# First maxima by matmuls over all 128 rows, with a zero-padded copy of the queries, and their inputs loaded earlier and in portions

## The chip, the cores and the metric

The kernel runs on one core of a Trainium2 chip. Its time is the device time of one execution in microseconds, the median of several runs. TensorE (PE) has a clock of two levels, 1.2 and 2.4 GHz; the profile gives the share that was granted, so that 0.50 is 1.2 GHz and 1.00 is 2.4 GHz.

## The reference

One layer of a vision transformer on 4 images of 56 x 56 = 3136 tokens, hidden size 192, 12 heads of 16:

```python
h = tokens(x)                                    # patches @ W + b + position embedding
q, k, v = heads(layernorm(h) @ W{q,k,v}.T + b{q,k,v})
scores = q @ k.T / 4 + chebyshev_bias(alphas)    # the bias has 6 terms for each head
h = h + softmax(scores) @ v
h = h + quantised_ffn(layernorm(h))              # rounded weights and activations, gelu
```

## The kernel before

Three stages follow each other: `token_phase`, `attention_phase`, `ffn_phase`. The change lies in the first, and in the names of the loading functions that the second calls too.

**Units.** `token_phase` runs over 28 units (`UNITS`) of 448 tokens, seven (`TILES`) for each image. In each unit TensorE makes the tokens (`front`, L292), turns the normalised tokens round (`turn`, L317 and L318), and makes queries and keys (L360, L362) and values (`values`, L327, L329), all in fp32. VectorE (DVE) adds the position embedding, takes mean and variance, normalises, and with ScalarE (ACT) and GpSimd (POOL) splits each product into three bf16 parts (high, middle, low). SyncE (SP) loads the input of a unit two units ahead (`load`), and stores its results to HBM (`store`).

**Keys and queries in halves.** The scores are bf16 matmuls over rows in which several products of parts are stacked: 3 x 16 rows of a head's parts and 16 rows of bias functions make 64 rows. A head's rows stand in partitions 0 to 63 or 64 to 127 (`e` is 0 or 1) of the tiles `A` (queries) and `B` (keys), with two heads side by side (`r`) and two sets of products (`s`). `A[0]` and `B[0]` are for the first group of four heads.

**First maxima.** A row's maximum is needed before its exponentials. The attention stage makes the maxima of each group of heads while it works on the group before. Those of the first group of the first image have no such place. They are made in `token_phase`, as soon as the first seven units are stored: 700 tiles of 128 queries x 448 keys. TensorE makes one with one matmul (L339) into one of two PSUM banks, and VectorE reduces it to one column (`reduce_max`, L471). The tiles come in pairs, `e` = 0 and then 1. `slot_tiles` deals the pairs out over 20 slots in each of the units from `FROM` = `TILES + 2` = 9 to 27, so that a slot has a pair or none; on TensorE each slot stands between two fp32 matmuls, and on VectorE between the steps of its other work:

```python
at = slice(e * HALF_ROWS, e * HALF_ROWS + MAX_ROWS)      # 63 rows: 0 to 62, or 64 to 126
pe_.wait_ge(s_read, t + 1)
nc.tensor.matmul(s_ps[:, t % 2, 0:TILE], A[0][at, r, 0, ...], B[0][at, r, 0, ...], ...)
```

**Bias functions.** In units 0 to 6 `bias(t)` makes one tile of the bias functions each (L303), which is split into parts like the products; in unit 7 it makes the constants of 25 chunks (L309, matmuls over 6 rows).

**Loads for the maxima.** SP runs its program in order. At the end of its unit 7 it issues 24 loads of `A[0]` and `B[0]` (`load_qk`, L106) and 24 of bias rows (`load_bias`, L82, L88, L91), and then goes on to unit 8, whose first step loads the input of unit 10. TensorE waits for all of these at the start of unit 9. The other sets and `A[1]`, `B[1]` are loaded in units 9, 11 and 13.

Of the kernel before, what the change touches and what calls it, by code (L numbers as in the profile page):

```python
# [73 lines left out]

def load_bias(eng, A, B, g_d, kb_d, g, loaded):

    of_group = slice(g * GROUP, (g + 1) * GROUP)
    for e in range(2):
        for s in range(SETS):
            row = e * HALF_ROWS + QK_ROWS  # L80
            for pa, _, a0, n in BIAS_ROWS[s]:
                eng.dma_start(A[row:row + n, :, s, 0:TOKENS],  # L82
                              g_d[pa, :, :].rearrange("(a h) t -> a h t", h=HEADS)[a0:a0 + n, of_group, :]
                              .rearrange("a (r e) t -> e a r t", e=2)[e]).then_inc(loaded, 16)
                row += n
            at, p0, p1 = CONST_ROWS[s]
            at += e * HALF_ROWS
            eng.dma_start(A[at:at + p1 - p0, :, s, 0:TOKENS],  # L88
                          g_d[p0:p1, of_group, :].rearrange("p (r e) t -> e p r t", e=2)[e]).then_inc(loaded, 16)
            for r in range(PAIRS):  # L90
# [4 lines left out]
BIAS_LOADS = 16 * 2 * (sum(len(r) for r in BIAS_ROWS) + SETS + SETS * PAIRS)  # L95


def load_qk(eng, A, B, qk_d, g, s, n, units, loaded):

    pa, pb = PARTS[s][n]  # L100
    for t, part, base in ((A, pa, 0), (B, pb, HIDDEN)):
        m, lo = divmod(base + g * GROUP * HEAD_DIM, 128)
        for r in range(PAIRS):
            for e in range(2):
                row, at = lo + (2 * r + e) * HEAD_DIM, e * HALF_ROWS + n * HEAD_DIM
                eng.dma_start(t[at:at + HEAD_DIM, r, s, 0:TOKENS].rearrange("d (u t) -> d u t", t=TILE),  # L106
                              qk_d[units, row:row + HEAD_DIM, m, part, :].rearrange("u d t -> d u t")).then_inc(loaded, 16)

# [15 lines left out]
def token_phase(nc, pat, wt, pe, wqk, wv, bias_r, alphas, key_rows, h_d, qk_d, v_d, g_d, kb_d, A, B, V0, row_max, neg_const):  # L124

    MAXES = CHUNKS * GROUP * TILES
    FROM = TILES + 2
    SLOTS = 20
    K1 = HIDDEN - 128
    with ExitStack() as ctx:  # L130
# [54 lines left out]
        v_out = [[sem(f"t_v_out{c}{p}") for p in range(2)] for c in range(2)]  # L185
        cleared, scores_in, bias0_in, rest_in = sem("t_cleared"), sem("t_scores_in"), sem("t_bias0_in"), sem("t_rest_in")
        const_ready, const_zero, const_copied = (sem("t_" + n) for n in ("const_ready", "const_zero", "const_copied"))
# [26 lines left out]
        def _(sp):  # L214
# [36 lines left out]
            for u in range(UNITS):  # L251
                if u + 2 < UNITS:
                    load(u + 2)
                store(u)
                if u == TILES - 1:
                    sp.wait_ge(kb_cast, 1)
                    sp.dma_start(kb_d, kb_b).then_inc(consts_out, 16)
                    sp.wait_ge(g_done, TILES)
                    sp.dma_start(g_d.rearrange("s r t -> r s t"), g_parts).then_inc(consts_out, 16)
                if u == TILES:  # L260
                    batch_stored(qk_out, QK_TILES)
                    for n in range(len(PARTS[0])):
# [4 lines left out]
                if u == TILES + 2:  # L267
                    for n in range(len(PARTS[0])):
                        load_qk(sp, A[0], B[0], qk_d, 0, 1, n, slice(0, TILES), rest_in)
                    load_bias(sp, A[1], B[1], g_d, kb_d, 1, rest_in)  # L270
                if u == TILES + 4:
                    for n in range(len(PARTS[0])):
                        load_qk(sp, A[1], B[1], qk_d, 1, 0, n, slice(0, TILES), rest_in)
                if u == TILES + 6:
                    for n in range(len(PARTS[0])):
                        load_qk(sp, A[1], B[1], qk_d, 1, 1, n, slice(0, TILES), rest_in)
# [6 lines left out]
            sp.wait_ge(rest_in, QK_LOADS // SETS * (2 * SETS - 1) + BIAS_LOADS + 32)  # L283

        @block.tensor
        def _(pe_):
# [11 lines left out]

            def bias(t):

                if t < TILES:
# [3 lines left out]
                elif t == TILES:  # L305
                    pe_.wait_ge(g_left, TILES)
# [84 lines left out]
        def _(dve):  # L391
# [7 lines left out]

            def bias(t):  # L400
                if t < TILES:
# [5 lines left out]
                elif t == TILES:  # L407
                    dve.wait_ge(const_ready, 1)
# [112 lines left out]
        def _(act):  # L521
# [28 lines left out]
            def body(u):  # L550
# [7 lines left out]
                if u < TILES:  # L558
                    bias_hi(u)
                split_hi(u, 0)  # L560
# [5 lines left out]
                split_mid(u, 1)  # L566
                if u < TILES:
                    bias_mid(u)
                split_mid(u, 2)
# [11 lines left out]
        @block.gpsimd  # L581
        def _(pool):
            for u in range(UNITS):
                for m in range(QK_TILES):
                    pool.wait_ge(mid_done, QK_TILES * u + (m + 1))
                    nc.gpsimd.tensor_tensor(parts[:, u % 2, m, LO, :], rest[:, u % 2 * QK_TILES + m, :], parts[:, u % 2, m, MID, :],  # L586
                                            ALU.subtract).then_inc(lo_done, 1)
                    if m == 1 and u < TILES:
                        pool.wait_ge(g_mid, u + 1)
                        nc.gpsimd.tensor_tensor(g_parts[:, LO, u * TILE:(u + 1) * TILE], g_rest[:, u % 2, :],  # L590
                                                g_parts[:, MID, u * TILE:(u + 1) * TILE], ALU.subtract).then_inc(g_done, 1)


def attention_phase(nc, ident_d, qk_d, v_d, g_d, kb_d, ctx_d, A01, B01, V0, row_max, neg_const):
# [27 lines left out]
    with ExitStack() as ctx:  # L622
# [66 lines left out]
        def _(sp):  # L689
# [6 lines left out]
            def load(b, g):  # L696
                for s in range(SETS):
                    for n in range(len(PARTS[0])):
                        load_qk(sp, A[g], B[g], qk_d, g, s, n, bass.ds(b * TILES, TILES), qk_in[g])

            load_bias(sp, A[2], B[2], g_d, kb_d, 2, bias_in)
            load_values(sp, V[1], v_d, 1, 0, v_in[1])

# [32 lines left out]
        def _(pe):  # L736
# [52 lines left out]
            def body(b, g, n, left):  # L789
# [4 lines left out]
                for it in range(TILES):  # L794
                    for k in range(CHUNKS):
# [9 lines left out]
                        if last and left == 2 and k == 0:  # L805
                            pe.wait_ge(qk_in[nng], (after(b, g) + int(nng == 2)) * QK_LOADS)
                            if nng == 2:
                                pe.wait_ge(bias_in, BIAS_LOADS)
                        if last and left and k == TURN // PER_STEP:
# [655 lines left out]
```

## Time and profile before

| | |
|---|---|
| median of 3 runs | 5844.01 us (5836.37 to 5850.09) |
| profiled execution | 5835.33 us, its span 5833.6 us |
| busy, share of the span | PE 95%, DVE 87%, ACT 69%, POOL 3% |
| mean granted TensorE clock | 0.919 |
| token stage | from 0 to about 831 us of the span |
| attention stage | from 831 to about 5434 us |
| feed-forward stage | from 5434 us to the end |

Busy shares are over the whole span. Within the token stage they differ from unit to unit: units 0 to 8 have no maxima and follow each other at 10 to 20 us, units 9 to 27 have some 37 tiles each and take about 35 us.

### The profile page before, as it was taken

What the parts mean: (1) busy time and instruction counts of PE and PEld (TensorE: products, weight loads), DVE (VectorE), ACT (ScalarE), POOL (GpSimd) and SP (SyncE); (2) the same over time, 40 slices, a digit from 0 to 9 for tenths busy, and PEclk for the clock granted to TensorE, in tenths of its full rate; (3) what the DMA queues carried; (4) which work ended last, traced back from release to release, by engine and by line L of the source; (5) the groups of instructions that cost most, each with busy time, mean ns of one, the idle gap of its engine ahead of it and who ended that gap; (6) DMA issues with size and microseconds to landing.
All of it is one profiled execution on the core that took longest, in us unless ns stands there. A gap on an engine that the chain in (4) does not pass through costs nothing. (4 is left out here: it accounts for less than half of the span.)

```text
span 5833.6 us, 130713 instructions
## 1 busy us (share of the span) xinstructions
PE 5564.2 (95%) x44912; PEld 2258.2 (39%) x44912; DVE 5053.3 (87%) x9694; ACT 4035.8 (69%) x4877; POOL 195.3 (3%) x151
## 2 busy tenths in 40 slices
PE   8899999999999999999999999999999999999566
PEld 5333323444444344444443444444443333311344
DVE  4677789999999999999999999999999999600588
ACT  3111117878778778787787887878878878899377
POOL 2000000000000000000000000000000000000321
PEclk9555559999999999999999999999999999999878
DMA  6531232030030020300301203003021000000611
GB/s 169 118 88 61 64 65 34 6 44 7 7 44 7 8 44 6 44 7 7 44 7 21 30 7 46 5 7 45 5 34 18 4 7 6 6 6 6 202 38 40
DMA packets 193553, 205.97 MB, mean 35 GB/s; under 512 B 57250, under 2 KB 171365, under 8 KB 192869
## 3 DMA queue, kind: packets, MB, share of 16 engines
q1 hardware_dynamic: 189352, 188.15, 15.4%
q10 hardware_dynamic: 3584, 9.64, 0.6%
q8 instruction: 384, 6.29, 0.5%
q14 instruction: 233, 1.90, 0.1%
HBM read 117.87 MB, written 79.23 MB: 34 GB/s over the span
## 5 line engine op out<-in xcount | busy, mean ns | idle before, releaser
L851 ACT ACTIVATE P<-st_ps 128x896 f32<-128x896 f32 x4200 | 3623.5, 915 | 908.3 <-PE st_ps L757 905.1
L877 DVE TENSOR_REDUCE tile_max<-s_ps 128x1 f32<-128x512 f32 (+1 forms) x7700 | 4124.7, 615 | 71.9 <-PE s_ps L752 69.6
L757 PE MATMUL st_ps<-A,B 64*128 64x448 bf16 x16800 | 2115.3, 350 | 18.1 <-issue 2.4
L766 PE MATMUL o_ps<-P,V 128*17 128x448 f32 x16800 | 1988.4, 545 | 4.4 <-ACT P L851 4.4
L752 PE MATMUL s_ps<-B,A 63*128 63x512 bf16 (+1 forms) x7700 | 1652.6, 358 | 36.4 <-DVE tile_max L877 24.5
L757 PEld LDWEIGHTS st_ps<-A,B 64*128 64x128 bf16 x16800 | 1079.3, 94 | 485.7 <-ACT P L851 285.2
L752 PEld LDWEIGHTS s_ps<-B,A 63*128 63x128 bf16 x7700 | 547.7, 93 | 1674.2 <-DVE tile_max L877 1468.4
L471 DVE TENSOR_REDUCE tile_max<-s_ps 128x1 f32<-128x448 f32 x700 | 404.1, 619 | 193.8 <-PE s_ps L339 191.3
L766 PEld LDWEIGHTS o_ps<-P,V 128*17 128x17 f32 x16800 | 278.1, 95 | 666.3 <-issue 649.7
L1111 DVE RECIPROCAL rec<-c_ps 112x48 f32<-112x48 f32 x28 | 12.4, 444 | 408.9 <-PE c_ps L1054 407.9
L533 ACT CAST parts<-qk_ps 128x448 bf16<-128x448 f32 x84 | 44.7, 532 | 336.3 <-PE qk_ps L362 336.3
L339 PE MATMUL s_ps<-B,A 63*128 63x448 bf16 x700 | 250.0, 551 | 2.7 <-DVE tile_max L471 2.7
L1199 POOL TENSOR_TENSOR h<-h,att 112x768 f32 (+1 forms) x28 | 50.6, 1808 | 4684.3 <-DVE att L1115 4657.9
L1237 PE MATMUL f_ps<-xqt,w1t 96*128 96x448 bf16 x336 | 93.3, 406 | 76.0 <-ACT act_sb L1335 71.8
L339 PEld LDWEIGHTS s_ps<-B,A 63*128 63x128 bf16 x700 | 53.2, 101 | 287.0 <-DVE tile_max L471 261.7
L360 PE MATMUL qk_ps<-xt,wqk_sb 128*128 128x448 f32 x168 | 137.1, 914 | 0.7 <-DVE rest L462 0.7
L1335 ACT ACTIVATE act_sb<-f_ps,b,s 128x448 f32<-128x448 f32 x168 | 107.8, 726 | 43.2 <-DVE hc L1308 42.9
L362 PE MATMUL qk_ps<-xt,wqk_sb 65*128 65x448 f32 x168 | 134.5, 899 | 0.0
L292 PE MATMUL tok_xt_ps<-wt_sb,pat_sb 65*112 65x192 f32 x224 | 86.6, 512 | 42.0 <-DMA pe_sb<-in_pe 33.4
L1054 PE MATMUL c_ps<-ident_f,cx 128*112 128x128 f32 x336 | 55.5, 330 | 61.0 <-DMA cx<-ctx_scratch 56.9
L586 POOL TENSOR_TENSOR parts<-rest,parts 128x448 bf16<-128x448 f32 x84 | 87.0, 1037 | 725.2 <-ACT parts L529 725.2
L573 ACT COPY v_sb<-v_ps 112x768 f32<-112x768 f32 x28 | 22.3, 798 | 104.4 <-PE v_ps L329 104.4
(122 smaller groups left out, 1703.4 us busy)
## 6 DMA issues: line engine op xcount, KB each, us to landing
qk_scratch<-parts SPq DMA_DIRECT2D x84, 336.0 KB, 2.2
A<-qk_scratch SPq DMA_DIRECT2D x288, 98.0 KB, 6.6
B<-qk_scratch SPq DMA_DIRECT2D x288, 98.0 KB, 7.4
ctx_scratch<-ctx_sb SPq DMA_DIRECT2D x84, 224.0 KB, 2.0
cx<-ctx_scratch SPq DMA_DIRECT2D x28, 672.0 KB, 5.2
v_scratch<-v_sb SPq DMA_DIRECT2D x28, 357.0 KB, 4.1
V<-v_scratch SPq DMA_DIRECT2D x12, 816.0 KB, 14.2
pe_sb<-in_pe SPq DMA_DIRECT2D x28, 336.0 KB, 4.7
```

The costliest lines, as they stand in the source:

```text
L339: nc.tensor.matmul(s_ps[:, t % 2, 0:TILE], A[0][at, r, 0, k * CHUNK:(k + 1) * CHUNK], B[0][at, r, 0, m * TILE:(m + 1) * TILE], start=True, ...
L360: nc.tensor.matmul(qk_ps[:, bank, 0:TILE], wqk_sb[:, 0, m * 128:(m + 1) * 128], xt[:, p, 0, :], start=True, stop=False)
L362: nc.tensor.matmul(qk_ps[:, bank, 0:TILE], wqk_sb[0:K1 + 1, 1, m * 128:(m + 1) * 128], xt[0:K1 + 1, p, 1, :], start=False, stop=True).then ...
L471: nc.vector.reduce_max(tile_max[:, t:t + 1], s_ps[:, t % 2, 0:TILE], axis=AX.X).then_inc(s_read, 1)
L586: nc.gpsimd.tensor_tensor(parts[:, u % 2, m, LO, :], rest[:, u % 2 * QK_TILES + m, :], parts[:, u % 2, m, MID, :], ALU.subtract).then_inc( ...
L752: nc.tensor.matmul(s_ps[:, bank(g, place(t)), 0:width], A[g][at, r, 0, k * CHUNK:(k + 1) * CHUNK], B[g][at, r, 0, first:first + width], st ...
L757: return nc.tensor.matmul(st_ps[:, r, e, 0:TILE], B[g][at, r, s, k * CHUNK:(k + 1) * CHUNK], A[g][at, r, s, it * TILE:(it + 1) * TILE], st ...
L766: mm = nc.tensor.matmul(o_ps[32 * h:32 * h + VW, 0:TILE], V[g][:, k, h, :], P[:, (g + step) % PB, h // 2, h % 2, :], start=(k == 0), stop= ...
L851: nc.scalar.activation(P[:, (g + step) % PB, r, :, :], st_ps[:, r, :, 0:TILE], ACT.Exp).then_inc(p_done, 1)
L877: nc.vector.reduce_max(tile_max[:, e, r, k, m:m + 1], s_ps[:, bank(g, place(t)), 0:width], axis=AX.X).then_inc(s_read, 1)
L1237: mm = nc.tensor.matmul(f_ps[:, m % FB, 0:TILE], w1t[:, c, m * 128:(m + 1) * 128], xqt[:, c, :], start=(c == 0), stop=(c == 1))
L1335: nc.scalar.activation(act_sb[:, m, :], f_ps[:, m % FB, 0:TILE], ACT.Gelu, bias=b1[:, m:m + 1], scale=s1[:, m:m + 1]).then_inc(S["gelu_don ...
```

## The change

The queries of the first maxima get a tile of their own, `Z`. It is zeroed once by GpSimd. Head `e` is loaded into rows 0 to 63 (`e` = 0) or 64 to 127 (`e` = 1) of its own columns, and the other 64 rows stay zero. So a tile's matmul goes over all 128 rows of `Z` and of `B[0]`: the keys of the other head meet zeros, and the result is the same. `A[0]` itself is loaded later, for the attention stage.

The bias functions are made two tiles a unit in units 0 to 3, the constants in unit 4. Their parts are stored at the end of SP's unit 3, and the bias rows of `Z` and `B[0]` loaded at the end of its unit 5. The products for the maxima are loaded in three portions of 8 loads, at the end of units 7, 8 and 9. The maxima begin one unit later, in unit 10, and the 700 tiles are dealt out over 18 units in place of 19. What else the attention stage needs is loaded in portions in units 12 to 23.

```diff
-    FROM = TILES + 2
+    FROM = TILES + 3
...
+        Z = sb("Z", [128, PAIRS, 2, PADDED], BF16)
...
+        BIAS_UNITS = -(-TILES // 2)
+
+        def bias_tiles(u):
+            return range(2 * u, min(2 * u + 2, TILES)) if u < BIAS_UNITS else range(0)
...
-                if u == TILES - 1:
+                if u == 3:
                     sp.wait_ge(kb_cast, 1)
                     sp.dma_start(kb_d, kb_b).then_inc(consts_out, 16)
                     sp.wait_ge(g_done, TILES)
                     sp.dma_start(g_d.rearrange("s r t -> r s t"), g_parts).then_inc(consts_out, 16)
-                if u == TILES:
-                    batch_stored(qk_out, QK_TILES)
-                    for n in range(len(PARTS[0])):
-                        load_qk(sp, A[0], B[0], qk_d, 0, 0, n, slice(0, TILES), scores_in)
+                if u == 5:
                     sp.wait_ge(consts_out, 32)
+                    sp.wait_ge(z_cleared, 1)
+                    load_bias_queries(sp, Z, lambda e: e, lambda e: e * HALF_ROWS + QK_ROWS, g_d, 0, 0, scores_in)
+                    load_bias_keys(sp, B[0], kb_d, range(1), scores_in)
+                if TILES <= u < TILES + 3:
+                    n = u - TILES
+                    if n == 0:
+                        batch_stored(qk_out, QK_TILES)
+                    load_product(sp, Z, lambda e: e, qk_d, PARTS[0][n][0], 0, 0, n, slice(0, TILES), scores_in)
+                    load_keys(sp, B[0], qk_d, 0, 0, n, slice(0, TILES), scores_in)
+                if u == TILES + 5:
+                    load_bias_keys(sp, B[0], kb_d, range(1, SETS), rest_in)
+                    load_bias(sp, A[0], g_d, 0, range(SETS), rest_in)
+                if u == TILES + 6:
                     sp.wait_ge(const_ready, 1)
-                    load_bias(sp, A[0], B[0], g_d, kb_d, 0, bias0_in)
...
-                        at = slice(e * HALF_ROWS, e * HALF_ROWS + MAX_ROWS)
                         pe_.wait_ge(s_read, t + 1)
-                        nc.tensor.matmul(s_ps[:, t % 2, 0:TILE], A[0][at, r, 0, k * CHUNK:(k + 1) * CHUNK],
-                                         B[0][at, r, 0, m * TILE:(m + 1) * TILE], start=True, stop=True).then_inc(s_full, 1)
+                        nc.tensor.matmul(s_ps[:, t % 2, 0:TILE], Z[:, r, e, k * CHUNK:(k + 1) * CHUNK],
+                                         B[0][:, r, 0, m * TILE:(m + 1) * TILE], start=True, stop=True).then_inc(s_full, 1)
...
                 if u == FROM:
                     pe_.wait_ge(const_copied, 2 * GROUPS)
-                    pe_.wait_ge(cleared, 4)
-                    pe_.wait_ge(scores_in, QK_LOADS // SETS)
-                    pe_.wait_ge(bias0_in, BIAS_LOADS)
+                    pe_.wait_ge(scores_in, QK_LOADS // SETS + 16 * 2 * len(BIAS_ROWS[0]) + BIAS_KEY_LOADS // SETS)
...
         @block.gpsimd
         def _(pool):
+            nc.gpsimd.memset(Z[:].rearrange("p r e t -> p (r e t)").bitcast(FP32), 0.0).then_inc(z_cleared, 1)
```

SP's queue at the end of its unit 7, in the kernel before (the products of queries and keys, then the bias rows, then the input of unit 10):

```order
L231 DMA v_scratch<-v_sb 112x4x204
L106 DMA A<-qk_scratch 16x7x448 x4
L106 DMA B<-qk_scratch 16x7x448 x4
...
L82 DMA A<-g_scratch 5x2x3136 x3
L88 DMA A<-g_scratch 1x2x3136
L91 DMA B<-kb_scratch 16x3136 x2
...
L220 DMA pat_sb<-in_x 64x448
L221 DMA pe_sb<-in_pe 112x768
```

And SP's queue after the change, from the end of its unit 5 to the start of its unit 8:

```order
L258 DMA v_scratch<-v_sb 112x4x204
L81 DMA Z<-g_scratch 5x2x3136 x6
L103 DMA B<-kb_scratch 16x3136 x4
L247 DMA pat_sb<-in_x 64x448
...
L117 DMA Z<-qk_scratch 16x7x448 x4
L117 DMA B<-qk_scratch 16x7x448 x4
L247 DMA pat_sb<-in_x 64x448
L248 DMA pe_sb<-in_pe 112x768
```

In place of 48 loads in one block there are 10 and then three times 8, with the input and the stores of a unit between them.

TensorE where the maxima begin, before (unit 9):

```order
L292 MATMUL tok_xt_ps<-wt_sb,pat_sb 112x192 x2
L339 MATMUL s_ps<-B,A 128x448 x2
L292 MATMUL tok_xt_ps<-wt_sb,pat_sb 112x192
...
L360 MATMUL qk_ps<-xt,wqk_sb 128x448
L339 MATMUL s_ps<-B,A 128x448 x2
L362 MATMUL qk_ps<-xt,wqk_sb 128x448
```

And after (unit 10):

```order
L330 MATMUL tok_xt_ps<-wt_sb,pat_sb 112x192 x2
L376 MATMUL s_ps<-B,Z 128x448 x2
L330 MATMUL tok_xt_ps<-wt_sb,pat_sb 112x192
...
L395 MATMUL qk_ps<-xt,wqk_sb 128x448
L376 MATMUL s_ps<-B,Z 128x448 x2
L397 MATMUL qk_ps<-xt,wqk_sb 128x448
```

The places of the pairs among the fp32 matmuls are the same; what moved is the operand of the pair, `A` to `Z`, and the unit in which they begin.

## Rows read from the trace of the kernel before

**Rows 1.** The page: busy time, granted TensorE clock in 40 slices, one group of instructions
```profile
PE 5564.2 (95%) x44912; PEld 2258.2 (39%) x44912; DVE 5053.3 (87%) x9694; ACT 4035.8 (69%) x4877; POOL 195.3 (3%) x151
...
PEclk9555559999999999999999999999999999999878
...
L766 PE MATMUL o_ps<-P,V 128*17 128x448 f32 x16800 | 1988.4, 545 | 4.4 <-ACT P L851 4.4
```

**Rows 2.** Stretches: from:to, length, busy time by engine, granted clock, DMA share, GB/s
```profile
0.00:101.00 101.00, 88.10 (x338) 57.07 (x338) 54.46 (x156) 45.12 (x89) 27.65 (x31) 0.97 0.56 166
...
132.00:163.00 31.00, 0.10 (x1) 0.13 (x1) 0.00 (x0) 0.68 (x1) 0.00 (x0) 0.56 0.94 174
163.00:831.00 668.00, 661.98 (x1520) 236.28 (x1520) 505.56 (x1027) 93.36 (x187) 58.77 (x57) 0.50 0.27 75
831.00:890.00 59.00, 48.74 (x107) 10.65 (x109) 56.69 (x116) 1.78 (x3) 0.00 (x0) 0.50 0.80 108
...
897.00:1100.00 203.00, 203.00 (x1884) 84.37 (x1880) 201.01 (x377) 163.20 (x192) 0.00 (x0) 1.00 0.06 11
```

**Rows 3.** VectorE, groups of instructions between 163 and 831 us
```profile
L471 DVE TENSOR_REDUCE tile_max<-s_ps 128x1 f32<-128x448 f32 x700 | 404.1, 619 | 193.8 <-PE s_ps L339 191.3
L462 DVE TENSOR_TENSOR rest<-qk_ps,parts 128x448 f32<-128x448 f32 x57 | 35.1, 616 | 0.3 <-issue 0.3
...
L428 DVE TENSOR_TENSOR h_sb<-tok_xt_ps,pe_sb 112x768 f32<-112x768 f32 x18 | 17.1, 948 | 0.2 <-PE tok_xt_ps L292 0.2
```

**Rows 4.** Timeline of TensorE in unit 9: start, length, instructions
```profile
169.90 0.56 PE L339 MATMUL s_ps<-B,A 63*128 63x448 bf16 x2
170.39 1.86 PE L362 MATMUL qk_ps<-xt,wqk_sb 65*128 65x448 f32 x2
...
182.75 0.95 PE L339 MATMUL s_ps<-B,A 63*128 63x448 bf16 x2
183.63 0.98 PE L329 MATMUL v_ps<-wv_sb,xt 65*112 65x192 f32 x2
```

**Rows 5.** Timeline of TensorE, unit 8 and the first matmuls of unit 9
```profile
121.79 1.52 PE L292 MATMUL tok_xt_ps<-wt_sb,pat_sb 65*112 65x192 f32 x8 [0.31 <-ACT xt L548]
123.15 0.92 PE L360 MATMUL qk_ps<-xt,wqk_sb 128*128 128x448 f32 x2
123.91 0.92 PE L362 MATMUL qk_ps<-xt,wqk_sb 65*128 65x448 f32 x2
...
131.03 0.49 PE L327 MATMUL v_ps<-wv_sb,xt 128*112 128x192 f32 x2
131.36 0.49 PE L329 MATMUL v_ps<-wv_sb,xt 65*112 65x192 f32 x2
162.90 1.59 PE L292 MATMUL tok_xt_ps<-wt_sb,pat_sb 65*112 65x192 f32 x4 [31.05 <-DMA pe_sb<-in_pe]
```

**Rows 6.** Timeline of SP's queue at the end of unit 7: issues
```profile
123.32 2.60 SPq L106 DMA_DIRECT2D A<-qk_scratch  x4
125.97 1.85 SPq L106 DMA_DIRECT2D B<-qk_scratch  x4
...
144.42 0.81 SPq L91 DMA_DIRECT2D B<-kb_scratch  x2
145.34 0.54 SPq L220 DMA_DIRECT2D pat_sb<-in_x  x1
```

**Rows 7.** DMA issues up to 900 us: KB each, median us to landing
```profile
B<-qk_scratch SPq DMA_DIRECT2D x72, 98.0 KB, 6.2
```

**Rows 8.** Timeline of TensorE, feed-forward stage
```profile
5568.74 4.46 PE L1237 MATMUL f_ps<-xqt,w1t 96*128 96x448 bf16 x12 [0.99 <-ACT xqt L1328]
...
5583.92 1.30 PE L1237 MATMUL f_ps<-xqt,w1t 96*128 96x448 bf16 x6
```

**Rows 9.** A stretch of the feed-forward stage, columns as in rows 2
```profile
5600.00:5820.00 220.00, 153.08 (x1054) 104.94 (x1053) 206.54 (x325) 178.06 (x216) 41.85 (x24) 0.83 0.13 36
```

**Rows 10.** TensorE, one group of instructions between 163 and 831 us
```profile
L339 PE MATMUL s_ps<-B,A 63*128 63x448 bf16 x700 | 250.0, 551 | 2.7 <-DVE tile_max L471 2.7
```

More of the change, by code:

```diff
@@ L72, in hold, with load_bias_queries, load_bias @@
     eng.sem_inc(passed, 1)
-def load_bias(eng, A, B, g_d, kb_d, g, loaded):
+def load_bias_queries(eng, t, at, rows, g_d, g, s, loaded):
     of_group = slice(g * GROUP, (g + 1) * GROUP)
     for e in range(2):
[L79 to L85, printed above, removed]
+        row = rows(e)
+        for pa, _, a0, n in BIAS_ROWS[s]:
+            eng.dma_start(t[row:row + n, :, at(e), 0:TOKENS],
+                          g_d[pa, :, :].rearrange("(a h) t -> a h t", h=HEADS)[a0:a0 + n, of_group, :]
+                          .rearrange("a (r e) t -> e a r t", e=2)[e]).then_inc(loaded, 16)
+            row += n
+def load_bias(eng, A, g_d, g, sets, loaded):
+    of_group = slice(g * GROUP, (g + 1) * GROUP)
+    for s in sets:
+        load_bias_queries(eng, A, lambda e: s, lambda e: e * HALF_ROWS + QK_ROWS, g_d, g, s, loaded)
+        for e in range(2):
             at, p0, p1 = CONST_ROWS[s]
@@ L89, in load_bias, with load_bias_keys @@
                           g_d[p0:p1, of_group, :].rearrange("p (r e) t -> e p r t", e=2)[e]).then_inc(loaded, 16)
+def load_bias_keys(eng, B, kb_d, sets, loaded):
+    for s in sets:
+        for e in range(2):
             for r in range(PAIRS):
@@ L92, in load_bias, with load_product, load_queries, load_keys @@
                               kb_d[s * KEY_ROWS:(s + 1) * KEY_ROWS, :]).then_inc(loaded, 16)
[L95 to L107, printed above, removed]
+BIAS_LOADS = 16 * 2 * (sum(len(r) for r in BIAS_ROWS) + SETS)
+BIAS_KEY_LOADS = 16 * 2 * SETS * PAIRS
+def load_product(eng, t, at, qk_d, part, base, g, n, units, loaded):
+    m, lo = divmod(base + g * GROUP * HEAD_DIM, 128)
+    for r in range(PAIRS):
+        for e in range(2):
+            row, to = lo + (2 * r + e) * HEAD_DIM, e * HALF_ROWS + n * HEAD_DIM
+            eng.dma_start(t[to:to + HEAD_DIM, r, at(e), 0:TOKENS].rearrange("d (u t) -> d u t", t=TILE),
+                          qk_d[units, row:row + HEAD_DIM, m, part, :].rearrange("u d t -> d u t")).then_inc(loaded, 16)
+def load_queries(eng, A, qk_d, g, s, n, units, loaded):
+    load_product(eng, A, lambda e: s, qk_d, PARTS[s][n][0], 0, g, n, units, loaded)
+def load_keys(eng, B, qk_d, g, s, n, units, loaded):
+    load_product(eng, B, lambda e: s, qk_d, PARTS[s][n][1], HIDDEN, g, n, units, loaded)
 N_PRODUCTS = SETS * len(PARTS[0])
@@ L185, in token_phase @@
         v_out = [[sem(f"t_v_out{c}{p}") for p in range(2)] for c in range(2)]
[L186 removed]
+        cleared, z_cleared, scores_in, rest_in = sem("t_cleared"), sem("t_z_cleared"), sem("t_scores_in"), sem("t_rest_in")
         const_ready, const_zero, const_copied = (sem("t_" + n) for n in ("const_ready", "const_zero", "const_copied"))
@@ L267, in _ @@
[L267 to L276, printed above, removed]
+                    sp.wait_ge(z_cleared, 1)
@@ new lines, in _ @@
+                if u == TILES + 5:
+                    load_bias_keys(sp, B[0], kb_d, range(1, SETS), rest_in)
+                    load_bias(sp, A[0], g_d, 0, range(SETS), rest_in)
+                if u == TILES + 6:
+                    sp.wait_ge(const_ready, 1)
+                    load_bias_keys(sp, B[1], kb_d, range(SETS), rest_in)
+                    load_bias(sp, A[1], g_d, 1, range(SETS), rest_in)
+                if TILES + 7 <= u < TILES + 10:
+                    n = u - TILES - 7
+                    load_queries(sp, A[0], qk_d, 0, 0, n, slice(0, TILES), rest_in)
+                    load_queries(sp, A[0], qk_d, 0, 1, n, slice(0, TILES), rest_in)
+                    load_keys(sp, B[0], qk_d, 0, 1, n, slice(0, TILES), rest_in)
@@ L277, in _ @@
+                if TILES + 10 <= u < TILES + 16:
+                    k, n = divmod(u - TILES - 10, 3)
+                    load_queries(sp, A[1], qk_d, 1, k, n, slice(0, TILES), rest_in)
+                    load_keys(sp, B[1], qk_d, 1, k, n, slice(0, TILES), rest_in)
+                if u == TILES + 16:
                     batch_stored(v_out, 1)
@@ L282, in _ @@
                 sp.wait_ge(*stored(v_out, u, 1))
-            sp.wait_ge(rest_in, QK_LOADS // SETS * (2 * SETS - 1) + BIAS_LOADS + 32)
+            sp.wait_ge(rest_in, QK_LOADS * 7 // 4 + 2 * BIAS_LOADS + BIAS_KEY_LOADS * 3 // 2 + 32)
         @block.tensor
@@ L297, in front, with bias @@
                 slot(3)
-            def bias(t):
-                if t < TILES:
+            def bias(u):
+                for t in bias_tiles(u):
                     at_least(pe_, g_left, t - 1)
@@ L304, in bias @@
                                      start=True, stop=True).then_inc(g_ready, 1)
-                elif t == TILES:
+                if u == BIAS_UNITS:
                     pe_.wait_ge(g_left, TILES)
@@ L398, in _, with bias @@
             nc.vector.memset(neg_const[:], 0.0).then_inc(const_zero, 1)
-            def bias(t):
-                if t < TILES:
+            def bias(u):
+                for t in bias_tiles(u):
                     dve.wait_ge(g_hi, t + 1)
@@ L406, in bias @@
                                             g_parts[:, HI, t * TILE:(t + 1) * TILE], ALU.subtract).then_inc(g_left, 1)
-                elif t == TILES:
+                if u == BIAS_UNITS:
                     dve.wait_ge(const_ready, 1)
@@ L557, in body @@
                     nc.scalar.copy(kb_b, kb_f).then_inc(kb_cast, 1)
-                if u < TILES:
-                    bias_hi(u)
+                for t in bias_tiles(u):
+                    bias_hi(t)
                 split_hi(u, 0)
@@ L566, in body @@
                 split_mid(u, 1)
-                if u < TILES:
-                    bias_mid(u)
+                for t in bias_tiles(u):
+                    bias_mid(t)
                 split_mid(u, 2)
@@ L587, in _ @@
                                             ALU.subtract).then_inc(lo_done, 1)
[L588 to L591, printed above, removed]
+                    for t in bias_tiles(u) if m == 1 else ():
+                        pool.wait_ge(g_mid, t + 1)
+                        nc.gpsimd.tensor_tensor(g_parts[:, LO, t * TILE:(t + 1) * TILE], g_rest[:, t % 2, :],
+                                                g_parts[:, MID, t * TILE:(t + 1) * TILE], ALU.subtract).then_inc(g_done, 1)
 def attention_phase(nc, ident_d, qk_d, v_d, g_d, kb_d, ctx_d, A01, B01, V0, row_max, neg_const):
@@ L698, in load @@
                     for n in range(len(PARTS[0])):
-                        load_qk(sp, A[g], B[g], qk_d, g, s, n, bass.ds(b * TILES, TILES), qk_in[g])
-            load_bias(sp, A[2], B[2], g_d, kb_d, 2, bias_in)
+                        load_queries(sp, A[g], qk_d, g, s, n, bass.ds(b * TILES, TILES), qk_in[g])
+                        load_keys(sp, B[g], qk_d, g, s, n, bass.ds(b * TILES, TILES), qk_in[g])
+            load_bias_keys(sp, B[2], kb_d, range(SETS), bias_in)
+            load_bias(sp, A[2], g_d, 2, range(SETS), bias_in)
             load_values(sp, V[1], v_d, 1, 0, v_in[1])
@@ L807, in body @@
                             if nng == 2:
-                                pe.wait_ge(bias_in, BIAS_LOADS)
+                                pe.wait_ge(bias_in, BIAS_LOADS + BIAS_KEY_LOADS)
                         if last and left and k == TURN // PER_STEP:
```

## The prediction

> **What bounds the kernel now.** I read the page first. TensorE is busy 95% of the span, and its clock stands at 0.5 in five slices near the start and close to full for most of the rest [rows 1]. Those slices are the token stage. The table of stretches gives it in numbers. In units 0 to 8 the clock is 0.97. Then comes a hole, 132 to 163 us, in which TensorE has 0.10 us of work. From 163 to 831 us, the 19 units with maxima, TensorE is busy 661.98 of 668 us at a clock of 0.50, while VectorE is busy 505.56 us [rows 2]. So this stage is bound by TensorE at 1.2 GHz. VectorE's longest wait there is for TensorE's tiles, 191.3 us [rows 3]. At 2.4 GHz VectorE would be the bound.
>
> Why is the clock low in a stage where TensorE never stops? The reader is to compare four stretches [rows 2]. (1) Units 0 to 8: fp32 matmuls over 128, 112 and 65 rows, clock 0.97. (2) 163 to 831: the same fp32 matmuls, and between them the pairs over 63 rows, busy 99%, clock 0.50. (3) 831 to 890: nothing but 63-row matmuls, one after another, busy 83%, clock 0.50. (4) From 897: the attention stage, whose score matmuls use both halves of the array and whose value matmuls use 128 rows [rows 1], clock 1.00. What parts (2) and (3) from (1) and (4) is not how busy TensorE is but the matmuls that fill half of the rows. The hole before (2) explains a low clock at 163 us, not one at 800 us.
>
> **The change part by part.** The sum is against the profiled execution, 5835.3 us (span 5833.6), which is 8.7 us below the median of the three runs.
>
> *The hole.* TensorE stands still for 31.05 us before unit 9, last for the input of unit 10 [rows 5]. That load stands on SP behind the block of 48, issued from 123.32 to 145.3 us [rows 6], and its data land late because the block's transfers lie ahead. After the change the 10 bias loads and two of the three portions are issued in units 5, 7 and 8, each beside a unit of some 10 us; 8 issues take 8 x 0.47 = 3.8 us (four in 1.85 us [rows 6]), so they are hidden. The third portion is not: unit 10 waits for it, and SP reaches it only once unit 9's values are copied. From TensorE's last matmul of unit 9: about 1.5 us for copy and store, 3.8 us of issues, 6.2 us to landing [rows 7], 11.5 us together. Gain 31.05 - 11.5 = 19.5 us. Bounds: 8 us (only the last load's landing counts) and 31 us (nothing gained).
>
> *Unit 9 without maxima.* One more unit of the first kind. Unit 8 ran from 121.79 to 131.9 us [rows 5]: cost 10.1 us.
>
> *Bias functions two a unit.* The same instructions in fewer units; units 0 to 3 get one more each, unit 4 has the constants in place of unit 7. Cost 0, between -3 and +5 us. The cover is that nobody waits for them before unit 5. Zeroing `Z` is at POOL's start, before its first product; no row shows a memset that size. Below, it costs nothing; above, some 10 us of POOL delay before unit 0's low parts, which two units of buffers take up. I take 0.
>
> *The stage with maxima.* This is the term that decides. Two things happen to a pair. First, its two matmuls no longer lie side by side in two halves of the array. A pair whose banks are free takes 0.49 us from its start to the next matmul (169.90 to 170.39), and one that has to wait for a bank 0.88 us [rows 4]. Two full matmuls of 448 columns one after another take 2 x 4.46 / 12 = 0.74 us at the low level and about 0.4 us at the high one, 6 of them in 1.30 us [rows 8]. Second, all 128 rows are used. If the clock follows the rows, as the four stretches say, it goes up.
>
> At the high level TensorE needs for a unit the 10.1 us of unit 8 and 19.4 pairs x 0.4 = 7.8 us, about 18 us, with some more for weight loads that interleaving exposes. VectorE needs more: it was busy 505.56 us, of which 404.1 us were reductions [rows 2, 3]. The rest, 101.5 us over 19 units, is 5.3 us a unit. With 18 units it has 500 us, 27.8 us a unit. So VectorE bounds the stage. How close to its busy time it comes is unknown: 99% in the attention stage (201.01 of 203 us [rows 2]) is one bound, 90% the other, since here each fp32 product (0.76 us a pair of instructions [rows 5]) stands between a bank's release and its refill. But most of those slots have VectorE's own other work beside them (0.62 and 0.95 us steps [rows 3]). I take 95%: 500 / 0.95 = 526 us, 29.2 us a unit.
>
> TensorE then idles a third of the time, and may drop to 1.2 GHz now and then. The feed-forward stage is such a stretch: bound by VectorE, TensorE busy 70%, clock 0.83, a third of the time low [rows 9]. While low here, a unit would take about 39 us (below) in place of 29.2; a third of the stage low makes 574 us, +48. I take +20 us, since every pair now fills the rows and the gaps are about a microsecond. Stage 546 us; bounds 505 (99%, never low) and 585.
>
> *Later loads.* The rest is loaded in units 12 to 23, up to 24 issues (some 11 us) behind a unit's stores, against 29 us for a unit and a look-ahead of two units: hidden. In the attention stage nothing changes.
>
> *Sum:* -19.5 + 10.1 + (546 - 668) = -131.5 us. That gives 5835.3 - 131.5 = 5703.8; with a third of the 8.7 us to the median, **5706 us**. Bounds of this case: stage 505 gives 5663, stage 585 gives 5743.
>
> **The rivals.**
>
> *A. The clock stays at 1.2 GHz.* It might not follow the rows that an instruction names, or zeros might not count. Place: the pairs, on TensorE, which stays the bound. Price: a pair goes to 0.74 us, and 0.84 if a weight load of 0.1 us shows, where it is 0.49 to 0.88 now, middle 0.68: +0.16 x 350 = +56 us. One unit's other work goes, (661.98 - 250.0) / 19 = 21.7 us [rows 2, 10]. The stage is 668 + 56 - 21.7 = 702 us, 39.0 us a unit, and the sum -19.5 + 10.1 + 34 = +25: 5860 us. If no pair gets longer it is 646 us and 5804; if all go from 0.49 to 0.74 us, 734 us and 5892. It decides against the change once the stage takes over 677.5 us, 37.6 us a unit. For it: stretch (2) had 128-row matmuls in it too and stayed low for 668 us. Against it: the four stretches. Chance 0.10.
>
> Here the Trainium skill speaks against the change. "TensorE: Matmul & The Clock Gate", Part 3, says that matmuls over few rows, placed in different row groups, run at the same time, and that a small one takes as long as a full one, so that joining a pair's halves only gives that up. That the halves overlap, the trace confirms (0.49 us for a pair). Part 1 of the same page lets the clock follow how busy TensorE is; by that rule it was busy before and is busy after, the change does nothing for the clock, and the time is rival A's. With this the trace does not agree: 661.98 of 668 us busy, clock 0.50.
>
> *B. The clock swings and is low for half of the stage or more.* Half low: 2 / (1/29.2 + 1/39) = 33.4 us a unit, 601 us, 5759 us; three quarters low: 648 us, 5806 us. For it: the feed-forward stage [rows 9]. While VectorE works on statistics and remainders (units' first half) TensorE waits for banks, and those are the thinnest stretches. Against: it should rise again in the next dense one. Chance 0.11.
>
> *C. The loads don't get out of the way:* the hole stays at 31 us because the third portion, or the input of unit 11, queues behind transfers. +19.5 us: 5725 us, inside my range. Chance 0.05.
>
> **How the numbers follow.** The forecast has 0.74, C 0.05, B 0.11, A 0.10. The likeliest case's own range is 5663 to 5743. The range for 8 in 10 takes the upper part of it, C and the milder half of B: 5665 to 5785. About 0.2% (12 us) is what a measurement can tell. Faster: the forecast, C and most of B, 0.88; within 0.2%: the edges of A and B, 0.03; slower: A, 0.09.
>
> **What would show it.** Right: a granted clock above 0.85 between the start of unit 10 and the end of the stage; unit starts some 30 us apart; VectorE's wait for tiles down from 191.3 us to about 30; VectorE busy 90% or more; a hole of about 12 us before unit 10; the stage's end near 700 us in place of 831, and the attention stage as long as before. Wrong: a clock of 0.50 there (A), which makes units of 39 us; a clock near 0.75 with units of 33 us or more (B); a hole of 30 us (C); or a VectorE that has gaps at a full clock, which would put the 95% wrong.

## The result, and the profile after

The changed kernel takes 5683.82 us (median of 4 runs, 5676.41 to 5689.65), the kernel before 5843.23 in the same session. The ratio is 0.9727, with a 95% interval of 0.9710 to 0.9743: 2.7% faster, 159 us. Forecast were 5706 us and a range of 5665 to 5785. The profiled span is 5684.9 us, 148.7 below the one before.

The page of the changed kernel, to be held against [rows 1]:

```profile
PE 5347.6 (94%) x44912; PEld 2235.9 (39%) x44912; DVE 5039.7 (89%) x9694; ACT 4038.5 (71%) x4877; POOL 201.0 (4%) x152
...
PEclk8899889999999999999999999999999999999777
```

The five slices at 0.5 are gone. TensorE is busy 217 us less with the same 44912 matmuls: they are not fewer, they run faster. The table of stretches says where. Its columns are from:to, length, busy time of TensorE's matmuls, of its weight loads (PEld, which bring in the operand that stays in the array), of VectorE, ScalarE and GpSimd, then granted clock, DMA share, GB/s:

```profile
0.00:73.00 73.00, 59.14 (x206) 36.85 (x206) 36.54 (x102) 30.48 (x59) 23.74 (x23) 0.93 0.48 139
73.00:97.00 24.00, 23.82 (x97) 18.33 (x98) 6.99 (x28) 5.12 (x12) 4.40 (x5) 0.64 0.59 186
97.00:151.00 54.00, 46.74 (x176) 32.89 (x175) 24.74 (x72) 20.85 (x41) 12.64 (x12) 0.81 0.66 177
151.00:171.00 20.00, 9.47 (x44) 6.53 (x43) 6.29 (x18) 5.12 (x10) 3.19 (x3) 0.80 1.09 273
...
172.00:674.00 502.00, 413.62 (x1474) 190.49 (x1473) 484.35 (x1008) 89.13 (x177) 55.77 (x54) 0.91 0.37 99
```

The last row corresponds to the stretch from 163 to 831 in [rows 2]: 502 us in place of 668, clock 0.91 in place of 0.50, TensorE busy 82% in place of 99%, VectorE 96% in place of 76%. The bound has passed from TensorE to VectorE. VectorE's groups in the same stretch, to be held against [rows 3]:

```profile
L506 DVE TENSOR_REDUCE tile_max<-s_ps 128x1 f32<-128x448 f32 x699 | 390.8, 617 | 29.6 <-PE s_ps L376 27.9
L490 DVE TENSOR_SCALAR xn<-h_sb,mv,inv_sd 112x192 f32<-112x192 f32 x68 | 35.2, 558 | 0.6
```

Its wait for tiles fell from 191.3 to 27.9 us. The units of the first kind did not stay as they were, though. TensorE in unit 4, before and in unit 7, and at the start of unit 10:

```profile
73.18 1.52 PE L330 MATMUL tok_xt_ps<-wt_sb,pat_sb 65*112 65x192 f32 x8 [0.47 <-ACT xt L583]
74.63 7.81 PE L347 MATMUL s_ps<-ba_sb,A 6*128 6x12 f32 x50
82.38 1.86 PE L395 MATMUL qk_ps<-xt,wqk_sb 128*128 128x448 f32 x2
...
116.00 0.49 PE L367 MATMUL v_ps<-wv_sb,xt 65*112 65x192 f32 x2
121.41 2.90 PE L330 MATMUL tok_xt_ps<-wt_sb,pat_sb 65*112 65x192 f32 x8 [4.91 <-DMA pe_sb<-in_pe]
124.10 1.70 PE L395 MATMUL qk_ps<-xt,wqk_sb 128*128 128x448 f32 x2
...
171.28 0.95 PE L330 MATMUL tok_xt_ps<-wt_sb,pat_sb 65*112 65x192 f32 x2 [10.45 <-DMA B<-qk_scratch]
```

The hole before the maxima is 10.45 us in place of 31.05 [rows 5]. But there is a new one of 4.91 us before unit 7, which waits for the input of unit 8. Behind it the pair of L395 takes 1.70 us in place of 0.92: the clock is low, and unit 7 takes 18.1 us (121.4 to 139.5).

The whole difference, from starts on the timelines:

| | before | after | difference |
|---|---|---|---|
| units 0 to 8 (before: to their last matmul's end; after: to unit 9's first) | 131.9 | 150.7 | +18.8 |
| unit 9 without maxima | | 10.1 | +10.1 |
| the hole (with the last matmul's end) | 31.0 | 10.5 | -20.5 |
| maxima, to the attention stage's first matmul | 671.2 | 507.1 | -164.1 |
| attention and feed-forward stages | 4999.5 | 5006.5 | +7.0 |
| span | 5833.6 | 5684.9 | -148.7 |

The table compares one profile of each kernel, and its first row is the least certain. In seven profiles of kernels that are the same up to there (the changed kernel, its control, five of the runs below), unit 9 begins anywhere from 143.4 to 155.2 us. In the two whose units 0 to 8 are as before (the kernel before, and the padding alone), unit 8 ends at 131.9 and 135.4 us. So the early units got longer by 8 to 23 us. Of the last +7.0 us, 2.5 lie in the attention stage and 4.5 behind it; their cause is open.

### The profile page after: what moved, and what is told of

Same layout as the page of the kernel before. It is cut to its first block and busy times, and to the rows that moved or that the text cites. A ratio compares the mean times of both kernels' runs of the same rounds, so it can differ in the third digit from the quotient of the medians.

```text
span 5684.9 us, 130731 instructions
## 1 busy us (share of the span) xinstructions
PE 5347.6 (94%) x44912; PEld 2235.9 (39%) x44912; DVE 5039.7 (89%) x9694; ACT 4038.5 (71%) x4877; POOL 201.0 (4%) x152
## 5 line engine op out<-in xcount | busy, mean ns | idle before, releaser
L790 PEld LDWEIGHTS s_ps<-B,A 63*128 63x128 bf16 x7700 | 548.0, 93 | 1676.0 <-DVE tile_max L915 1469.5
L506 DVE TENSOR_REDUCE tile_max<-s_ps 128x1 f32<-128x448 f32 x700 | 391.4, 617 | 29.6 <-PE s_ps L376 27.9
L376 PE MATMUL s_ps<-B,Z 128*128 128x448 bf16 x700 | 262.9, 395 | 77.1 <-DVE tile_max L506 74.8
L376 PEld LDWEIGHTS s_ps<-B,Z 128*128 128x128 bf16 x700 | 69.3, 99 | 284.6 <-DVE tile_max L506 281.3
L395 PE MATMUL qk_ps<-xt,wqk_sb 128*128 128x448 f32 x168 | 90.6, 624 | 12.8 <-DVE rest L497 12.8
L564 ACT CAST parts<-rest 128x448 bf16<-128x448 f32 x84 | 47.3, 565 | 72.7 <-DVE rest L497 72.7
L397 PE MATMUL qk_ps<-xt,wqk_sb 65*128 65x448 f32 x168 | 86.3, 598 | 0.0
```

Of the source, the lines that this page charges most:

```text
L376: nc.tensor.matmul(s_ps[:, t % 2, 0:TILE], Z[:, r, e, k * CHUNK:(k + 1) * CHUNK], B[0][:, r, 0, m * TILE:(m + 1) * TILE], start=True, stop ...
L395: nc.tensor.matmul(qk_ps[:, bank, 0:TILE], wqk_sb[:, 0, m * 128:(m + 1) * 128], xt[:, p, 0, :], start=True, stop=False)
L397: nc.tensor.matmul(qk_ps[:, bank, 0:TILE], wqk_sb[0:K1 + 1, 1, m * 128:(m + 1) * 128], xt[0:K1 + 1, p, 1, :], start=False, stop=True).then ...
L506: nc.vector.reduce_max(tile_max[:, t:t + 1], s_ps[:, t % 2, 0:TILE], axis=AX.X).then_inc(s_read, 1)
L790: nc.tensor.matmul(s_ps[:, bank(g, place(t)), 0:width], A[g][at, r, 0, k * CHUNK:(k + 1) * CHUNK], B[g][at, r, 0, first:first + width], st ...
```

## The experiments

"Stage" is the time from the first to the last matmul of the maxima. It is 665 us before and 501 us after. In the diffs, `...` stands for what is left out.

**Halves again.** All of the change stays but the full rows.

```diff
+                        at = slice(e * HALF_ROWS, e * HALF_ROWS + MAX_ROWS)
-                        nc.tensor.matmul(..., Z[:, r, e, ...], B[0][:, r, 0, ...], ...)
+                        nc.tensor.matmul(..., Z[at, r, e, ...], B[0][at, r, 0, ...], ...)
```

> The change without the full rows: everything of it stays (loads in portions, Z, start in unit 10), but a maximum's matmul goes over 63 rows of Z and B[0] again, rows 0 to 62 for e=0 and 64 to 126 for e=1. Theory (the clock follows the rows that the matmuls fill): granted clock 0.50 in the stage with maxima, units of some 36 us, stage about 646 us in place of 507, time about 5824 us. Rival (the loads and their order brought the gain): clock about 0.9 and time within 15 us of the changed kernel's 5684.

Measured: 5829.47 us, ratio 0.9981 (0.9972 to 0.9991). The row of the stage:

```profile
171.00:817.00 646.00, 644.00 (x1473) 227.03 (x1472) 498.55 (x1007) 87.80 (x177) 55.78 (x54) 0.50 0.29 77
```

Clock 0.50 and 646 us, both as expected. With the rows as they were, the loads, the portions and the later start are worth 11 us by the ratio, 15 by the medians, of the 159; the full rows bring the rest.

**Both matmuls in one half.** This separates the rows from the overlap.

```diff
-                        nc.tensor.matmul(..., Z[:, r, e, ...], B[0][:, r, 0, ...], ...)
+                        nc.tensor.matmul(..., Z[0:MAX_ROWS, r, 0, ...], B[0][0:MAX_ROWS, r, 0, ...], ...)
```

> As the change, but both matmuls of a pair go over the same rows 0 to 62, with the queries of e=0 (the maxima of e=1 repeat those of e=0). So they can't overlap in the array, and still fill half of its rows. Theory (rows filled): clock 0.50, the stage about 700 us (two matmuls of 0.37 us and a weight load of 0.1 for a pair), time about 5880 us, slower than before. Rival (giving up the overlap made TensorE stream for longer, and this raised the clock): clock about 0.9 and about 5684 us.

Measured: 5901.85 us, ratio 1.0099 (1.0082 to 1.0116), 1% slower than before. Its stage, 716 us:

```profile
173.00:889.00 716.00, 714.54 (x1473) 217.01 (x1472) 498.66 (x1007) 88.85 (x176) 55.67 (x54) 0.50 0.26 70
```

And its pairs on the timeline:

```profile
182.21 0.92 PE L376 MATMUL s_ps<-B,Z 63*128 63x448 bf16 x2
183.06 1.86 PE L395 MATMUL qk_ps<-xt,wqk_sb 128*128 128x448 f32 x2
```

A pair now takes 0.85 us (182.21 to 183.06) where overlapping ones took 0.49 [rows 4]. TensorE is busy 99.8% of the stage, streams as many columns one after another as in the changed kernel, and the clock stays at 0.50. So giving up the overlap is not what raised it. What is left between this run and the changed kernel is the number of rows.

What rival A would have cost, this run does not show, since two full matmuls are shorter than two half ones that don't overlap. The changed kernel has some at the low level (granted clock 0.50 from 184.8 to 187.1 us):

```profile
184.87 0.95 PE L376 MATMUL s_ps<-B,Z 128*128 128x448 bf16 x2
185.61 1.65 PE L397 MATMUL qk_ps<-xt,wqk_sb 65*128 65x448 f32 x2
```

The pair takes 0.74 us, and the fp32 pair behind it 1.49 (the next matmul starts at 187.10). In the kernel before, these two were 0.49 and 1.79 us (170.39 to 172.18), in this run 0.85 and 1.80 (183.06 to 184.86). Together that is 2.28 us before, 2.65 here and 2.23 padded: at 1.2 GHz too, padding cost TensorE nothing in such a place. What half rows gain by the overlap, they lose in the fp32 pair beside them. The weight loads point to the reason. In the padded kernel the fp32 weights start to load 0.37 us ahead of their matmul (185.24); in the run with halves they start with it (176.93 and 176.94).

**Ones for zeros in the padding.**

```diff
-            nc.gpsimd.memset(Z[:]....bitcast(FP32), 0.0).then_inc(z_cleared, 1)
+            nc.gpsimd.memset(Z[:]....bitcast(FP32), 1.0019378662109375).then_inc(z_cleared, 1)   # two bf16 ones
```

> As the change, but the padding of Z is ones in place of zeros (the first maxima then hold the sum of the other head's keys too). Theory (the rows that an instruction names count, whatever they hold): same clock, 0.90 in the stage, and 5684 us within 10. Rival (the zeros keep part of the array quiet, so that the clock is lower than it could be): clock above 0.95 in the stage, time some 5 to 10 us lower.

Measured: 5690.08 us, ratio 0.9742 (0.9725 to 0.9758), stage 502 us, clock 0.91. The same as with zeros. Rows that hold zeros count as much as others. This is shown for zeros in `Z`, the operand that is loaded as weights; the rows of `B[0]` that stream over it hold the other head's keys in every run.

**The padding alone,** in the kernel before: `Z` and the 128-row matmuls, with the block of loads, the bias functions and the start in unit 9 left as they were.

> The kernel before with the zero-padded Z and matmuls over 128 rows alone: all else as it was, the block of loads at the end of unit 7, the start in unit 9, the bias functions one a unit; 12 loads of A[0] are added in unit 15 and 6 small ones in the block. Theory: the hole stays at 31 us or a little more, units of some 27.5 us, 19 of them 525 us in place of 668, clock 0.9: about 5700 us. Against the changed kernel it loses the hole's 20 us and wins back what units 0 to 8 lost there (19 us). Rival (the loads in portions are needed for the units to run at 28 us): stage over 560 us, time above 5735.

Measured: 5712.66 us, ratio 0.9776 (0.9759 to 0.9792). The row of its stage:

```profile
172.00:700.00 528.00, 421.80 (x1518) 199.21 (x1516) 491.26 (x1025) 94.14 (x186) 58.79 (x57) 0.91 0.36 97
```

The hole was 35.8 us; the block had grown by six loads. The padding alone brings 131 us, the rest of the change 26 to 29 on top of it, where it brought 11 to 15 without it: the difference between 0.9776 and 0.9731 (control, below) is outside both intervals. Expected were about 5700 us, 13 less than measured. Where the time went stands in the trace:

```profile
238.15 0.98 PE L308 MATMUL tok_xt_ps<-wt_sb,pat_sb 65*112 65x192 f32 x2 [10.84 <-DMA pe_sb<-in_pe]
```

It is a second hole. The other sets are still loaded in one block at the end of unit 9, from 201 to 223 us, with the input of unit 11 behind it. When a unit took 35 us this block was hidden; with units of 28 us it is not. So the later portions, for which the prediction reckoned nothing, are part of what makes the padding pay.

**One full matmul in a pair.** A dose between the second run and the changed kernel.

```diff
+                        at = slice(0, 128) if e else slice(0, MAX_ROWS)
-                        nc.tensor.matmul(..., Z[:, r, e, ...], B[0][:, r, 0, ...], ...)
+                        nc.tensor.matmul(..., Z[at, r, e, ...], B[0][at, r, 0, ...], ...)
```

> As the change, but only the second matmul of a pair goes over all 128 rows; the first goes over rows 0 to 62 of Z and B[0]. Nothing overlaps in either. Theory (the clock follows the rows filled, summed over what TensorE does): between the run with both matmuls in half the rows (clock 0.50, stage 716 us) and the change (0.90, 502 us); it can rise in the dense places and fall again, a granted clock of 0.6 to 0.85 and a stage of 540 to 640 us, time 5720 to 5820. Rival (one full matmul in reach is enough): clock 0.9, 5684 us. Second rival (it needs all of them): 0.50 and about 5900 us.

Measured: 5810.45 us, ratio 0.9932 (0.9914 to 0.9950). The row of its stage:

```profile
172.00:795.00 623.00, 585.33 (x1471) 236.47 (x1469) 497.71 (x1007) 89.26 (x177) 55.69 (x54) 0.62 0.30 80
```

The clock is 0.62, so it was up for a quarter of the stage. It is neither all nor nothing, and 623 us lie between 716 and 502. A clock that swings, as in rival B, does occur, but with fewer rows filled.

**Half of a tile reduced.** It takes work from VectorE alone.

```diff
-                        nc.vector.reduce_max(tile_max[:, t:t + 1], s_ps[:, t % 2, 0:TILE], axis=AX.X)
+                        nc.vector.reduce_max(tile_max[:, t:t + 1], s_ps[:, t % 2, 0:TILE // 2], axis=AX.X)
```

> As the change, but VectorE reduces only the first 224 of a tile's 448 columns (the maxima leave out half of the keys), so that its work on a tile falls from 0.58 to about 0.34 us. Theory (VectorE bounds the stage at 96% busy, TensorE at 2.4 GHz needs 18 us of a unit and some more for weight loads): the stage falls from 502 to about 380 us, 21 us a unit, clock 0.95 or more, since TensorE waits less; time about 5565. Rival (TensorE and the two banks set the unit at the full clock too): the stage stays over 460 us.

Measured: 5561.44 us (one run; 122 us below the changed kernel). A row over most of the stage, and 5 us beyond its end:

```profile
172.00:555.00 383.00, 342.69 (x1457) 171.97 (x1455) 342.19 (x1003) 89.29 (x177) 56.85 (x54) 1.00 0.50 131
```

The stage takes 385 us (165.4 to 550.0), 116 less, and the clock is 1.00: with less waiting between its matmuls TensorE's clock no longer falls. So VectorE's reductions were the bound, as they were said to be.

**Where the loads stand.** Four kernels in one session, the first the changed kernel again.

> The changed kernel once more, as the measure for the three runs beside it: 5684 us within 8.

Measured: 5686.36 us, ratio 0.9731 (0.9718 to 0.9744).

Loads before the stores, in units 6 to 9:

```diff
                     load(u + 2)
+                if u == 6:
+                    ...                      # the bias rows, which were behind store(5)
+                if TILES <= u < TILES + 3:
+                    ...                      # the three portions, which were behind store(u)
                 store(u)
```

> As the change, with the bias rows and the three portions issued before the stores of units 6 to 9 (in place of after those of 5 and 7 to 9), where SP waits for GpSimd anyway. Theory: the third portion then runs beside unit 9, so that the hole of 10.45 us before unit 10 shrinks to 2 us or less; the input of unit 8 no longer stands behind ten bias loads, so that the hole of 4.91 us goes, and with it the stretch at 1.2 GHz that followed it and made unit 7 of TensorE 18 us long in place of 10. Together up to 23 us: about 5662. Rival (the loads' transfers, not their issue, make TensorE wait): the holes move and stay as long, time within 6 us of the control.

Measured: 5680.55 us, ratio 0.9713 (0.9699 to 0.9727). The holes went as forecast: 1.8 us before unit 10, none before unit 7. But the gain over the control is 6 us by the medians and 11 by the ratios, where 23 were expected, and the two intervals overlap. A new wait had come. VectorE's row in the table of waits between 110 and 160 us (in total, times, longest):

```profile
DVE h_sb L463 <- DMA h_scratch<-h_sb: 12.8, 2, 9.0
```

Before the first portion SP waits for unit 6's results to land, and the store of `h` now stood behind this; VectorE waits for that store before it writes `h_sb` again.

The constants moved into unit 10, beside this (1) and alone (2):

> As the run with the loads before the stores, and the bias constants (50 matmuls over 6 rows) moved from unit 4 to the start of unit 10. They take 7.8 us in either place, but in unit 4 the clock falls behind them and the unit takes 23.4 us in place of 18. Theory: 3 to 6 us less than without the move, about 5657. Rival: the stage with maxima starts at 1.2 GHz and pays the same there, no difference.

> As the change, with the constants alone moved to the start of unit 10, into the hole of 10.45 us in which TensorE waits for the third portion. Theory: 7.8 us of matmuls and some 5 us of unit 4 at 1.2 GHz go, about 5671 us. Rival: what they delay in unit 4 was hidden, and units 5 to 9 wait for their inputs instead, time within 5 us of the control.

Measured: (1) 5678.30 us, ratio 0.9717 (0.9704 to 0.9731); (2) 5685.15 us, ratio 0.9723 (0.9710 to 0.9736). Neither can be told from its partner. In (2) unit 4 took 15.0 us on the timeline in place of 23.4, 4.9 of them a wait for the input of unit 6, and unit 10 began 5.6 us earlier. The median shows 1 us, the ratios 5. The 15 us that were expected (5686 to 5671) are ruled out, a gain of some 5 is left open.

Loads behind the store of `h` and ahead of the other stores:

```diff
                 sp.dma_start(h_rows[u], h_sb[:, p, :, :]).then_inc(h_out[p], 16)
+                if u == 6: ...               # as above
+                if TILES <= u < TILES + 3: ...
                 for m in range(QK_TILES):
```

> As the run with the loads before the stores, but each portion is issued behind the store of h and ahead of the stores of queries and keys. In that run SP waited before the first portion for unit 6's stores to land, with the store of h behind it, and VectorE waited up to 9.0 us for that. Theory: this wait goes; unit 7 of TensorE takes some 10 to 12 us in place of 17, the hole before unit 10 stays at 2 us, time 5670, 6 to 10 us below the run before it and 15 below the control. Rival: the wait moves to the stores of queries and keys, for which ScalarE waits two units later, no gain over that run.

Measured: 5671.52 us, ratio 0.9705 (0.9692 to 0.9718). Unit 7 takes 11.8 us (118.2 to 130.0), and what is left of the hole is this row:

```profile
156.13 0.88 PE L330 MATMUL tok_xt_ps<-wt_sb,pat_sb 65*112 65x192 f32 x4 [1.73 <-DMA B<-qk_scratch]
```

Unit 8 now takes 14.4 us in place of 11.2, with a hole of 1.73 us at its start and a clock of 0.64. The interval meets that of the control at the edge: 13 to 15 us better than the changed kernel, and the lowest time of this study with whole maxima. It can't be told from the run with the loads before all stores (0.9713, 0.9699 to 0.9727); that the wait for the store of `h` was what held that run back is seen on the timeline, not in the time.

## Why the prediction was right, point by point

*What bounds the kernel, and why the clock is low.* Right. The comparison of four stretches [rows 2] said that matmuls over half of the rows keep the clock down. The runs with halves (0.50), with one half and no overlap (0.50), with one full matmul (0.62) and with full ones (0.91, whatever the padding holds) show it, one after another. Two things qualify it. Stretch (3) is 102 half-row matmuls of 107, not all. And how half-row matmuls count when they overlap stays open: in the attention stage from 897 to 1100 us, 1128 of 1884 matmuls are over 63 or 64 rows, and the clock is 1.00, while the overlapping halves of this stage kept it at 0.50.

*The stage with maxima.* The mechanism was right, the sizes were not. For what had been 668 us the forecast was 546, a gain of 122 us; measured was a gain of 164, to 507 us by the table above and 501 between the first and the last matmul, at the prediction's own bound for the best case, 505. Go by the row from 172 to 674 above. Of the 44 us between 546 and 502, 16 are VectorE's work: 484.35 us in place of 500. In one row of its timeline 20 reductions take 10.90 us, 0.545 each:

```profile
194.59 10.90 DVE L506 TENSOR_REDUCE tile_max<-s_ps 128x1 f32<-128x448 f32 x20
```

Before, it was 404.1 / 700 = 0.577 us each [rows 3], with the same mean length of one (619 and 617 ns): those that never wait for a tile follow each other more closely. The other 28 are idle time: 18 us in place of 26 (the share of 95%) and 20 (stretches at the low level). These stretches do occur; a clock of 0.91 is nearly a fifth of the stage at 1.2 GHz. In slices of 10 us VectorE is busy 93% where the clock is below 0.90 and 99% elsewhere, and 13.6 of its idle us lie in the first kind. So the low level cost at most some 14 us in all, where the two terms made 46. The prediction took 39 us for a unit at the low level, which is rival A's price for the pairs, too high by the rows above. That TensorE falls mainly where it waits for VectorE fits the run with half of the reduction, but was not followed fall by fall.

*The hole.* 19.5 us forecast, 20.6 measured (31.05 to 10.45). Its 11.5 us were made up rightly: from unit 9's last matmul it was 1.2 us for copy and store, 4.0 for the 8 issues and 5.2 to landing. *Unit 9* cost 10.1 us, as forecast.

*Bias functions and early portions at no cost.* This step was wrong: 0 forecast (-3 to +5), +18.8 us measured (8 to 23 over the profiles). Two things were missed. First, the ten loads in unit 5 stand ahead of the input of a later unit, the same mistake as in the kernel before on a smaller scale; the cover named, "a unit of some 10 us", was counted for the issues and not for the unit that waits behind them. The hole is 4.91 us, and unit 7 behind it, at the low clock, takes 18.1 us where 10.1 would do. In seven other profiles with such a hole (4.6 to 5.5 us) unit 7 takes 12.3 to 18.0 us, so the low clock behind it costs 2 to 8. Second, matmuls over few rows pull the clock down here as well: the 36-row products of the bias functions, now two in a row, make units 1 and 2 3.0 and 2.6 us longer, of which 1.1 each are the added product's own; the clock there is 0.88 and 0.77, before 1.00 and 0.86. The constants add 13.5 us to unit 4 (23.4 in place of 9.9) where they had added 10.7 to unit 7. Units 4 to 6, free of bias functions, give 4.4 us back. It is the very rule on which the forecast rests, and it was not applied to the part that was moved. The last of the runs takes 11 us from units 6 and 7, gives 3 back in unit 8, and takes 9 from the hole before unit 10; the units with bias functions stay. Zeroing `Z` took GpSimd 5.4 us at its start, half of the 10 supposed; no run shows what it costs.

*The sum.* That the total came near is partly luck. The stage gave 42 us more than forecast, the early units took 19 and the stages behind the maxima 7, and hole and unit 9 were right within 1: 149 us on the span in place of 131. One error covered part of the other.

*Rivals.* A is refuted by the changed kernel itself, B by its clock of 0.91, C by the hole of 10.45 us. A's price of +56 us for the pairs was too high by the rows above: it left out that half rows lengthen the fp32 matmuls beside them, and the run with both matmuls in one half came near its 702 us (716) for another reason, so this is no support for it. By the rule of the Trainium skill ("TensorE: Matmul & The Clock Gate", Part 1) the clock follows how busy TensorE is. The traces do not agree with it as it stands: at 99.8% busy the clock was 0.50, at 82% it was 0.91. Part 3 of the page is borne out as far as it goes: among half-row matmuls the overlap is worth 0.36 us a pair where the banks are free (0.85 - 0.49), and 0.20 on average over the stage ((716 - 646) / 350). Against full rows this is no gain here, since the fp32 pair beside it is 0.30 us longer.

## What to carry to other kernels

If TensorE never stops and its clock is still low, look at how many rows its matmuls fill, and compare stretches of the same trace. Filling them with zeros gives up the overlap of the halves and can bring the clock back to full, until another engine becomes the bound; here the stage went from 665 to 501 us, with VectorE the bound at 96%. Half-row matmuls alone do not decide it (the attention stage has many and runs at 1.00), so try it on one stage. Price the neighbours too: the matmuls beside the pairs got shorter even at the low clock. Loads that were hidden behind slow units come to light when the units get faster. And an order of loads is judged by what stands behind them on their queue, stores too, since a buffer may wait for a store.

## What the hardware showed beyond this

VectorE's normalisation (`xn`, 112 x 192, SBUF to SBUF) got longer though nothing in it changed: mean 464 ns before, 558 ns after, 731 ns with half of the reduction. Sorted by whether a GpSimd instruction ran at the same time, those without one take 368 or 369 ns in all three kernels, and those with one 564, 747 and 852 ns on average. The share with one is 35 of 72, 34 of 68 and 51 of 68. The Trainium skill ("SBUF — State Buffer", "SBUF: two separate sides") has VectorE and GpSimd contend for a shared pair of ports, which one holds for a whole instruction; the traces agree in direction. No run took GpSimd's work away, so the cause is argued, not shown. It is worth some 6 us of the stage.

The clock in units 0 to 3 falls at other places from run to run. In eleven profiles of kernels that are the same up to there, unit 3 begins anywhere from 59.8 to 66.3 us.
